# Key, query, gate and FFN gate/up projections as seven block products instead of eight, one sequence at a time

## The edit

Two weight blocks of 128 outputs (key and query of a head, the gates of two heads, or FFN gate and up of a chunk) form a unit. With the 1024 tokens of one sequence a unit is a 2x2 by 2x2 block product (outputs x input halves by input halves x 512-token blocks). Before, these were eight block products of six matmuls each; now they are seven of six (`unit` on PE), of sums and differences of blocks. The sums of weights are made on POOL for each unit (`unit_sums`), those of the input on DVE once per sequence and stage (`x_sums`), and the results are put together on DVE by five additions of 128x512 out of PSUM per unit, `u2` with a copy on ACT ahead. All seven weight blocks and all seven input blocks are split in high and low parts; each head's and chunk's weights are loaded and split once for each sequence. The work goes one sequence at a time: 32 attention slots (a head and 1024 tokens each, with a unit of gates in every even one), and 32 FFN slots. The input blocks are made anew for the second sequence's attention (`gen` 1), the first sequence's FFN (2) and the second one's FFN (3). The residual goes to HBM and comes back.

```diff
-            def slot(i, kk, ln=None, rms=None, before=0):
-                c = Step(i, kk)
...
-                project(A, "k", c.tc).then_inc(proj["k"], 1)
...
-                project(A, "q", c.tc).then_inc(proj["q"], 1)
...
-                project(B, "g", c.tc).then_inc(proj["g"], 1)
...
-            def f_project(c, which, n, done):
...
-                project(f_banks(c)[which], n, c.tc).then_inc(done, 1)
...
+P1, P6, P7, P2, P5, P4, P3 = range(7)
+PRODUCTS = 7
+W_OF = {P1: 0, P2: 1, P4: 2, P6: 3, P7: 4, P5: 5, P3: 6}
+B11, B21, B22, T4, T1, T2, T3, B12 = range(8)
+X_OF = {P1: B11, P2: B21, P3: B22, P4: T4, P5: T1, P6: T2, P7: T3}
+W_PARTS = {P1: 2, P2: 2, P4: 3, P6: 1, P7: 1, P5: 4, P3: 4}
...
+            def unit_sums(u):
+                wait_apart(pool, w_loaded, DMA * (u + 1), DMA)
+                wait_some(pool, w_ready, 4 * u)
+                nc.gpsimd.tensor_tensor(wsum[:, 2, :], wraw[:, 1, 0:256], wraw[:, 1, 256:512], ALU.add).then_inc(w_sum, 1)
+                minus(wsum[:, 1, :], wraw[:, 0, 0:256], wraw[:, 1, 0:256]).then_inc(w_sum, 1)
+                pool.wait_ge(w_sum, 4 * u + 1)
+                minus(wsum[:, 0, :], wsum[:, 2, :], wraw[:, 0, 0:256]).then_inc(w_sum, 1)
+                pool.wait_ge(w_sum, 4 * u + 3)
+                minus(wsum[:, 3, :], wraw[:, 0, 256:512], wsum[:, 0, :]).then_inc(w_sum, 1)
...
+            def low_c(u):
+                pool.wait_ge(w_hi_done, 4 * u + 1)
+                minus(w_lo[:, 3:5, :], wsum[:, 0:2, :], w_hi[:, 3:5, :].bitcast(F32)).then_inc(w_ready, 1)
...
+            def renew_x(gen):
+                pool.wait_ge(x_sum, 4 * gen + 1)
+                low_x(T1, quadrant(xraw, 0, 0), gen)
+                low_x(B22, quadrant(xraw, 1, 1), gen)
...
+            def cast_c(u, after=True):
+                if after:
+                    act.wait_ge(prod, PRODUCTS * (u - 1) + P7 + 1)
+                act.wait_ge(w_sum, 4 * u + 3)
+                nc.scalar.copy(w_hi[:, 3:5, :], wsum[:, 0:2, :]).then_inc(w_hi_done, 1)
...
+            def keep_p1(u):
+                act.wait_ge(prod, PRODUCTS * u + P1 + 1)
+                wait_some(act, x12_done, u)
+                nc.scalar.copy(u2[:, :], A[:, :]).then_inc(c1_done, 1)
...
+            def x_sums(gen, raw, step, spare):
+                b11, b12, b21, b22 = (quadrant(raw, k2, beta) for k2 in range(2) for beta in range(2))
+                if step == 1:
+                    nc.vector.tensor_tensor(b11, b12, b11, ALU.subtract).then_inc(x_sum, 1)
+                elif step == 2:
+                    nc.vector.tensor_tensor(b12, b22, b12, ALU.subtract).then_inc(x_sum, 1)
+                elif step == 3:
+                    dve.wait_ge(x_sum, 4 * gen + 1)
+                    nc.vector.tensor_tensor(spare, b22, b11, ALU.subtract).then_inc(x_sum, 1)
+                else:
+                    dve.wait_ge(x_sum, 4 * gen + 3)
+                    nc.vector.tensor_tensor(b21, spare, b21, ALU.subtract).then_inc(x_sum, 1)
...
+            def add_u2(u):
+                dve.wait_ge(c1_done, u + 1)
+                dve.wait_ge(prod, PRODUCTS * u + P6 + 1)
+                nc.vector.tensor_tensor(u2[:, :], B[:, :], u2[:, :], ALU.add).then_inc(u2_done, 1)
+            def add_u3(u):
+                dve.wait_ge(prod, PRODUCTS * u + P7 + 1)
+                dve.wait_ge(u2_done, u + 1)
+                nc.vector.tensor_tensor(u3[:, :], C[:, :], u2[:, :], ALU.add).then_inc(u3_done, 1)
+            def add_x22(u, to):
+                dve.wait_ge(prod, PRODUCTS * u + P5 + 1)
+                dve.wait_ge(u3_done, u + 1)
+                nc.vector.tensor_tensor(to, B[:, :], u3[:, :], ALU.add).then_inc(x22_done, 1)
+            def add_x21(u, to):
+                dve.wait_ge(prod, PRODUCTS * u + P4 + 1)
+                nc.vector.tensor_tensor(to, u3[:, :], C[:, :], ALU.subtract).then_inc(x21_done, 1)
+            def add_x12(u, to):
+                dve.wait_ge(prod, PRODUCTS * u + P3 + 1)
+                nc.vector.tensor_tensor(to, B[:, :], u2[:, :], ALU.add).then_inc(x12_done, 1)
...
+            def slot(i, k, half, sums=False, norm=None, gen=None):
+                c, p = Slot(i, k, half), Slot(i, k - 1, half)
+                u = c.kq
+                add_u2(u)
+                add_u3(u)
+                dve.wait_ge(sig_done, 4 * c.s + 1)
+                nc.vector.tensor_tensor(kk[:, 0, :], A[:, :], kk[:, 0, :], ALU.mult).then_inc(a_used, 1)
+                wait_some(dve, q_dec_done, 2 * c.s)
+                add_x22(u, qq[:, 1, :])
+                add_x21(u, qq[:, 0, :])
+                dve.wait_ge(sig_done, 4 * c.s + 2)
+                nc.vector.tensor_tensor(qq[:, 1, :], qq[:, 1, :], sg[:, 0, :], ALU.mult).then_inc(q_done, 1)
+                add_x12(u, kk[:, 1, :])
+                dve.wait_ge(sig_done, 4 * c.s + 3)
+                nc.vector.tensor_tensor(qq[:, 0, :], qq[:, 0, :], sg[:, 1, :], ALU.mult).then_inc(q_done, 1)
+                dve.wait_ge(sig_done, 4 * c.s + 4)
+                nc.vector.tensor_tensor(kk[:, 1, :], kk[:, 1, :], sg[:, 0, :], ALU.mult).then_inc(k_done, 1)
+                if not c.first:
+                    gate_output(p, 0)
+                    gate_output(p, 1)
+                    o_low(p.s, 0)
+                mask(c, 0)
+                if not c.first:
+                    o_low(p.s, 1)
+                scan(c, 0)
+                mask(c, 1)
+                scan(c, 1)
+                if gen is not None:
+                    dve.wait_ge(x_ready[B11], x_made(B11, gen))
+                    x_sums(gen, xraw, 1, None)
+                    x_sums(gen, xraw, 2, None)
+                if norm is not None:
+                    statistics_late(norm)
+                    scale_and_shift(BLOCKS + norm)
+                if gen is not None:
+                    low_x(T3, quadrant(xraw, 0, 1), gen)
+                    dve.wait_ge(x_ready[T3], x_made(T3, gen))
+                    x_sums(gen, xraw, 3, quadrant(xraw, 0, 1))
+                    low_x(T2, quadrant(xraw, 0, 1), gen)
+                if c.even:
+                    u = c.gg
+                    add_u2(u)
+                    add_u3(u)
+                    add_x22(u, gates[:, 3, :])
+                    add_x21(u, gates[:, 2, :])
+                    add_x12(u, gates[:, 1, :])
+                if sums:
+                    rms_factor(0)
+                if not c.first:
+                    if isinstance(c.s, int) and c.s in (1, HEADS + 1):
+                        dve.wait_ge(acc_zero, p.half + 1)
+                    add_outputs(p.s, p.half)
+                if gen is not None:
+                    dve.wait_ge(x_ready[B21], x_made(B21, gen))
+                    x_sums(gen, xraw, 4, quadrant(xraw, 0, 1))
+                    low_x(T4, quadrant(xraw, 1, 0), gen)
...
+            def f_slot(j, half, sums=False, norm=None, gen=None):
+                c = Chunk(j, half)
+                u = c.unit
+                out_half = half if not isinstance(j, int) or j else (1 if half == 0 else 0)
+                add_u2(u)
+                add_u3(u)
+                if sums:
+                    rms_factor(1)
+                add_x22(u, qq[:, 1, :])
+                add_x21(u, qq[:, 0, :])
+                if not c.first:
+                    f_multiply(c, 0)
+                add_x12(u, kk[:, 1, :])
+                if c.first:
+                    end = Slot(2 * PAIRS - 1, 1, 1)
+                    gate_output(end, 0)
+                    gate_output(end, 1)
+                    o_low(end.s, 0)
+                    o_low(end.s, 1)
+                else:
+                    f_multiply(c, 1)
+                if gen is not None:
+                    dve.wait_ge(x_ready[B11], x_made(B11, gen))
+                    x_sums(gen, xraw, 1, None)
+                    x_sums(gen, xraw, 2, None)
+                if isinstance(j, int) and j == 1:
+                    dve.wait_ge(r_back[half], 2 * DMA)
+                add_outputs(c.s - 1, out_half)
+                if c.first:
+                    f_multiply(c, 0)
+                    f_multiply(c, 1)
+                o_low(c.s, 0)
+                o_low(c.s, 1)
+                if norm is not None:
+                    statistics_late(2 + norm)
+                    scale_and_shift(BLOCKS + 2 + norm)
+                if gen is not None:
+                    low_x(T3, quadrant(xraw, 0, 1), gen)
+                    dve.wait_ge(x_ready[T3], x_made(T3, gen))
+                    x_sums(gen, xraw, 3, quadrant(xraw, 0, 1))
+                    low_x(T2, quadrant(xraw, 0, 1), gen)
+                    dve.wait_ge(x_ready[B21], x_made(B21, gen))
+                    x_sums(gen, xraw, 4, quadrant(xraw, 0, 1))
+                    low_x(T4, quadrant(xraw, 1, 0), gen)
...
+            def unit(u, gen=None, states_before=None):
+                for n, bank in ((P1, A), (P6, B), (P7, C), (P2, A), (P5, B), (P4, C), (P3, B)):
+                    pe.wait_ge(w_ready, 4 * u + W_PARTS[n])
```

(292 more changed lines are left out.)

1451 lines of the change are left out of this document (738 added, 713 removed).

## The program it belongs to

```python
h = W[ids] + 2.0 * lora_A[:, ids].T @ lora_B.T                 # (2, 1024, 512)
x = layernorm(h)
qkv = silu(x @ w_qkv.T)                                        # 16 heads x (q, k, v) x 128
# per head, blocks of tokens, s = slope of the head:
#   o = ((q k^T) * diag_decay) v  +  (q * q_decay) kv_state
#   kv_state = block_decay * kv_state + (k * k_decay)^T v
out = norm_w * o / sqrt(mean(o * o, over all 2048) + 1e-6)
h = h + (sigmoid(x @ w_gate.T) * out) @ w_out.T
x = layernorm(h)
h = h + (silu(x @ w_g.T) * (x @ w_u.T)) @ w_down.T             # hidden size 2048
```

## Baseline

| | |
|---|---|
| time, median of 3 runs | 1758.64 us (1758.38 to 1758.95) |
| span of the profiled execution | 1756.5 us |
| PE busy | 1716.1 us (98%), 8512 matmuls |
| DVE busy | 814.8 us (46%) |
| ACT busy | 506.6 us (29%) |
| POOL busy | 365.2 us (21%) |
| DMA | 76.10 MB, mean 43 GB/s |
| chain that ended last | PE 95%, DVE 3%, issue 1%, POOL 1%, ACT 1% |
| additions of squares, one per attention step (64) | first begins at 244.0 us, last at 1200.2 us |

### One profiled run, no edit

One profiled execution on the slowest core, in us unless ns is written; L12 is line 12 of the kernel. 1 busy time (PEld: TensorE's weight loads), 2 busy tenths in 40 slices (PEclk: granted clock), 3 DMA queues, 4 the chain that ended last, 5 costly groups with the idle time before them and its releaser, 6 DMA issues.

```text
span 1756.5 us, 23653 instructions
## 1 busy us (share of the span) xinstructions
PE 1716.1 (98%) x8512; PEld 1422.0 (81%) x8512; DVE 814.8 (46%) x1481; ACT 506.6 (29%) x839; POOL 365.2 (21%) x310
## 2 busy tenths in 40 slices
PE   4999999999999999999999999998999999999998
PEld 3888878888888888888888888886878878887887
DVE  5400044444444444444444444478545544454445
ACT  3422233323322332333233223345211121112111
POOL 7200012212322222232122223232011011011010
PEclk9999999999999999999999999999999999999999
DMA  3333321101110110111011101100010001000002
GB/s 103 119 120 119 119 72 43 36 20 40 42 36 24 42 36 30 36 42 36 24 42 38 34 24 42 32 18 18 18 30 24 18 24 30 18 24 24 24 18 96
DMA packets 40745, 76.10 MB, mean 43 GB/s; under 512 B 4576, under 2 KB 4832, under 8 KB 40720
## 3 DMA queue, kind: packets, MB, share of 16 engines
q1 hardware_dynamic: 29712, 54.66, 9.6%
q10 hardware_dynamic: 9216, 16.78, 3.3%
q0 software_dynamic: 1792, 4.33, 0.9%
HBM read 54.78 MB, written 20.97 MB: 43 GB/s over the span
## 4 chain that ended last, share of the span: by engine, by line
PE 95%; DVE 3%; issue 1%; POOL 1%; ACT 1%; DMA 0%; DVEq 0%; POOLq 0%; ACTq 0%
PE bank_a L868 9%; PE bank_a L869 9%; PE bank_a L870 9%; PE bank_b L870 6%; PE bank_b L868 6%; PE bank_b L869 6%; PE bank_o L983 3%; PE bank_st L1037 3%; PE bank_kv L1045 3%; PE bank_o L986 3%; PE bank_kv L868 2%; PE bank_kv L870 2%; PE bank_kv L869 2%; PE bank_st L868 2%; PE bank_st L869 2%; PE bank_st L870 2%
## 5 line engine op out<-in xcount | busy, mean ns | idle before, releaser
L868 PE MATMUL bank_a<-xn_hi,w_hi 128*128 128x512 f32 x640 | 263.6, 412 | 0.9 <-ACT work L464 0.8
L340 POOL TENSOR_TENSOR w_lo<-raw,w_hi 128x512 fp32r<-128x512 f32 x108 | 139.4, 1291 | 557.8 <-ACT w_hi L393 557.8
L869 PE MATMUL bank_a<-xn_lo,w_hi 128*128 128x512 f32 x640 | 253.0, 395 | 0.0
L870 PE MATMUL bank_a<-xn_hi,w_lo 128*128 128x512 f32 x640 | 253.0, 395 | 0.0
L694 DVE TENSOR_TENSOR work<-bank_a,work 128x512 f32<-128x512 f32 x128 | 88.5, 692 | 248.7 <-ACT work L510 133.9
L328 POOL TENSOR_TENSOR ssq<-ssq,work 128x512 f32<-128x512 f32 x64 | 84.9, 1327 | 453.6 <-ACT work L420 453.6
L870 PE MATMUL bank_b<-xn_hi,w_lo 128*128 128x512 f32 x384 | 152.5, 397 | 0.0
L868 PE MATMUL bank_b<-xn_hi,w_hi 128*128 128x512 f32 x384 | 152.4, 397 | 0.0
L869 PE MATMUL bank_b<-xn_lo,w_hi 128*128 128x512 f32 x384 | 151.4, 394 | 0.0
L870 PEld LDWEIGHTS bank_a<-xn_hi,w_lo 128*128 128x128 f32 x640 | 120.2, 188 | 28.9
L868 PEld LDWEIGHTS bank_a<-xn_hi,w_hi 128*128 128x128 f32 x640 | 120.7, 189 | 25.2 <-issue 1.2
(11 more groups left out here) (204 smaller groups left out, 3525.7 us busy)
## 6 DMA issues: line engine op xcount, KB each, us to landing
raw<-attn_w SPq DMA_DIRECT2D x80, 256.0 KB, 2.7
v_store<-work SPq DMA_DIRECT2D x16, 1024.0 KB, 4.2
v_toks<-v_store ACTq DMA_DIRECT2D x64, 256.0 KB, 2.6
raw<-ffn_w SPq DMA_DIRECT2D x48, 256.0 KB, 2.6
out<-h SPq DMA_DIRECT2D x16, 256.0 KB, 2.0
a_tok<-lora_a,idx POOLq DMA_INDIRECT x16, 2.3
h<-table,idx POOLq DMA_INDIRECT x16, 3.6
work<-lora_b SPq DMA_DIRECT2D x3, 32.0 KB, 1.8
```

The lines of the kernel that those rows point to most:

```text
L340: nc.gpsimd.tensor_tensor(w_lo[n][:, :], raw[n][:, :], w_hi[n][:, :].bitcast(F32), ALU.subtract).then_inc(w_ready[n], 1)
L868: nc.tensor.matmul(to, w[0][w_at], x[0][x_at], start=start, stop=False)
L869: nc.tensor.matmul(to, w[0][w_at], x[1][x_at], start=False, stop=False)
L870: return nc.tensor.matmul(to, w[1][w_at], x[0][x_at], start=False, stop=stop)
```

## Measured

Slower: a run takes 7.7% more time than it did.

The kernel after takes 1891.8 us (1890.5 to 1896.9, four runs) against 1758.5 us before: a ratio of 1.077 (95% interval 1.075 to 1.078), 133 us slower. The prediction was 1720 us, range 1685 to 1765, with 0.80 on faster.

A forecast was written before the change was run, and what follows sets the result against it. The prediction took PE to bound the kernel where the change acts. Its terms summed as 1759 - 112 + 81 = 1728 us, taken as 1720 because some waits would overlap uncounted slack; the range was 1685 to 1765.

The forecast's parts named there:

- The gain of 480 matmuls at 234 ns, 112 us, on the path: On PE, 6 of 48 matmuls go from each of 80 units, saving 112 us, all of it on the path.
- 15.4 plus 0.5 of waiting: FFN slot: 66 matmuls take PE 15.4 us; the down projection's fifth tile waits 0.5 us for DVE, 16 us in all.
- Helpers have room: DVE's added work fits beside PE: 11.8 against 15.4 us per FFN slot, about 40 against 56 in two attention slots.
- 0.8 us of waiting per attention slot, 25 us: Attention slots: PE waits within each slot, given as 0.8 us per slot, 25 us in all.
- Three renewals of the input blocks, 30 us: Input blocks made anew three times across ACT, POOL and DVE: about 12 us of waiting each, less in attention, 30 us.
- 10 us for the norms between the stages and the tail: Norms between the stages, now within single tightly filled slots, and the longer tail: 10 us more.
- The way to the other side: DVE sets each slot's pace: 2 us in each of 64 slots, 40 us at renewals, giving 1775 us; slower had chance 0.16.

## Afterwards

### Why the prediction was wrong

The main cause of the slower time is an order of work, not a load: in each attention slot POOL makes the weight sums behind the masking of a table that ACT has only just made, ACT's cast waits for those sums, and the sigmoid of the keys is late behind the cast, so that PE's seventh product waits 2.7 us for its bank. With the weight sums moved ahead of the mask, and nothing else changed, the kernel took 1788.7 us instead of 1891.8: 103 us less, of the 133 by which it was slower than before. The prediction was 1720 us, range 1685 to 1765.

- **The gain of 480 matmuls at 234 ns, 112 us, on the path: right.** PE's matmuls fell from 8512 to 8032. With the sums ahead, two attention slots take 340 / 6 = 56.7 us (60.7 for the same work before), and I had counted about 56. In the second sequence's FFN a slot takes 15.66 us (the same multiply of DVE begins at 1704.25 and 1719.91 us in two slots that follow each other; 16.9 for two steps before), where I had 15.4 plus 0.5 of waiting.
- **Helpers have room: right, and not enough.** DVE worked 61% of the steady attention stretch with the late sigmoid and did the same 240 us of work in 340 instead of 390 us without it. I had read from busy shares that DVE's 40 us fit beside PE's 56 in a pair of slots. They do, but the product waits for one result, and that depends on the order in three engines' programs.
- **0.8 us of waiting per attention slot, 25 us: the step that failed.** It measured 2.7 us per slot of waiting and 1.5 us of lost clock, and undoing the order gave back 103 us in all. The prediction had worked out a chain of waits for the FFN slot only (last block sum, SiLU, multiply) and set 0.8 us for attention beside it without one, as if ACT's sigmoid came on time. It did not follow ACT's program upstream: exponential, POOL's mask, three weight sums of 0.73 us, cast, table load of 1.28 us, sigmoid.
- **The clock was left out of the sum.** I had read the granted clock of before as 1.00 in all stages behind the first 80 us, and priced every wait at its own length. In the kernel after, 27 of 29 waits of 2.7 us are followed by 3.4 us at 1.2 GHz. Over the whole span PE should have been busy 112 us less than 1716 and was busy 1673, so an estimated 69 us went into slower matmuls. The trace of before held the warning: around its one long wait between the stages, 4.76 us that end at 1228.75, the clock was at half for 7 x 2 x (0.22 + 0.27) = 6.9 us, which a mean over the stage hides (stretch, length, busy us of PE, PEld, DVE, ACT and POOL, granted clock, DMA share, GB/s):

```profile
1222.00:1229.00 7.00, 2.24 (x11) 1.56 (x10) 6.55 (x25) 2.88 (x5) 0.00 (x0) 0.78 0.00 0
1229.00:1236.00 7.00, 7.00 (x32) 6.28 (x32) 4.37 (x8) 2.61 (x6) 0.00 (x0) 0.73 0.00 0
```

- **Three renewals of the input blocks, 30 us: right mechanism, mis-sized.** With the weight sums ahead they measured 55 us (1788.7 against 1733.4 us without them). The two in attention, which I had called the cheaper ones, stopped PE for 13.0 us each, with half clock around it, and the sums on DVE took up to 3.35 us where POOL was splitting at the same time, instead of 1.22. What that slowing alone cost wasn't measured.
- **10 us for the norms between the stages and the tail: too low as far as is known.** Leaving out the work between the stages gave 50 us (1733.4 to 1683.5), 28 us of it waits of PE, where PE's waits between the stages came to 7 us before. Only the part beyond what this work cost before counts against the change, and that part wasn't measured by itself. The first key product on PE also began 10 us later than before (235.0 against 225.2 us), which I had at nothing.
- **The way to the other side** that I named, DVE as the pace-setter at 1775 us, is not what happened: with only DVE's order changed, the block sums ahead of the multiply that needs the sigmoid, the kernel took 1845.1 us, 47 us less than after, and PE waited 1.8 us at the state product for ACT's result instead. The rival's own terms also don't give 1775: 2 us in each of 64 slots and 40 us of renewals make 1759 - 112 + 128 + 40 = 1815.

The ledger from the runs: 1683.5 us for the slots and the start, 50 for the work between the stages, 55 for the renewals, 103 for the order of POOL's work, which gives 1891.8. Without the last term the kernel is still 1.7% slower than before; without the renewals as well it took 1733.4 us, 1.4% less than before.

### What to carry to other kernels

When a change puts new producers in front of PE, write down for each product which result frees its bank and follow that result back through the programs of all engines, in program order, with the table loads: busy shares don't show a cast that waits for a sum that waits for a mask. Price a wait of PE of some 3 us at more than itself, since the clock fell behind nearly every one here (2.7 us of waiting cost 4.2), and look at the clock around single waits, not at its mean over a stage. If moving one consumer moves the wait instead of removing it, the producer is the cause: look one engine further up.

### What the runs showed of the hardware

- Behind 27 of 29 waits of 2.7 us at the seventh product, between full-rate matmuls, the granted clock was at 1.2 GHz for 3.4 us; behind the two others it stayed at 2.4. With the block sums first, ten waits of 1.74 to 1.82 us between 325 and 640 us left a mean granted clock of 0.98, against 0.95 with the waits of 2.7. The waits of 0.29 us in each FFN slot left it at 1.00 over the 235 us.
- DVE and POOL delay each other where both read SBUF. The 128x1024 subtraction of DVE took 1.22 us with POOL idle and 3.35 us while POOL split input blocks; POOL's 128x512 addition of squares beside DVE's subtractions took 2.25 us instead of 1.28. The split of the output (L1107, two SBUF operands) took 961 ns on average where its like took 692 and 709 before. Additions of 128x512 that read PSUM stayed at 0.68 to 0.69 us on average. The Trainium skill, "SBUF — State Buffer", section "SBUF: two separate sides", says that DVE and GpSimd hold a shared port pair as an exclusive lock for a whole instruction, among others a DVE operation with two SBUF inputs against a GpSimd one that reads SBUF; the longer times beside POOL, and the unchanged ones of additions with one SBUF operand, agree.
- A switch of ACT's function set between exponential and sigmoid cost 1.28 us each of the 64 times in the trace, and in the slot shown the activation began 0.02 us behind it.
